# Attention outputs, second norm, gate and routing moved to earlier iterations, with a clear on Pool between transfers of rows

### What is the reference?

```python
x = x + xattn(layernorm(x), ctx, ctx, Wq, bq, Wk, bk, Wv, bv, Wo, bo)   # 16 heads, causal, softmax
x = x + ffn(layernorm(x), ...)

# ffn
logits = h @ gate_w.T
scores = sigmoid(logits)
sc = scores + gate_bias
group_scores = top_k(sc.reshape(-1, 8, 4), 2)[0].sum(-1)
gidx = top_k(group_scores, 4)[1]              # 4 of 8 groups stay
tki = top_k(masked, 8)[1]                     # 8 of 32 experts for each row
tkw = take_along_axis(scores, tki); tkw = tkw / (tkw.sum(-1) + 1e-20) * 2.5
routed = sum over the 8 experts of  w_down(silu(w_gate h) * (w_up h)) * weight
shared = silu(h @ sh_gate.T) * (h @ sh_up.T) @ sh_down.T
return routed + shared
```

### Which lines change?

The steps of a batch follow in fewer iterations: the residual of batch i-1 in iteration i (was i-2), turned rows and logits of batch i-2 in iteration i, routing, positions and destinations of a pair all in iteration 2p+4 (was 2p+6 and 2p+7). For that TensorE's projection moves ahead of the scores of the next batch; the projected outputs go to bank 6, where the values were, and `values` waits for the residual that has read them; the logits get columns of their own in bank 7. Pool writes all row numbers ahead (`xr` has a buffer for each batch) and sends batch B-3 after the scale of batch B (was B-5). Behind each transfer of the first ten batches Pool clears a tile `pause` of 176 columns that nothing reads.

```diff
--- before.py
+++ after.py
@@ -35,6 +35,7 @@
 EPS = 1e-5
 ROUTE_SCALE = 2.5
 CST = P + TG + BG
+LOGITS = D + KC * S
 MASKED = -1e30
 TAKEN = -3e38
 NOWHERE = -2e38
@@ -51,7 +52,7 @@
 RING = 12
 ROUNDS = TILES // RING
 LEVELS = T // P + 1
-XR = 8
+XR = NB
 YR = 4
 NSUM = 3
 NS = 2 * NG
@@ -152,6 +153,7 @@
         ve2 = tmp("ve2", [S, 4])
         rstd2 = tmp("rstd2", [S, 4])
         nmr2 = tmp("nmr2", [S, 4])
+        pause = tmp("pause", [S, 176])
         part.close()
         room = used[0] - before
         before = used[0]
@@ -206,7 +208,7 @@
 
         logit_psum = sem("logit_psum"); tanh_ready = sem("tanh_ready"); step = sem("routing_step")
         mask_ready = sem("mask_ready"); weights_ready = sem("weights_ready"); pos_psum = sem("pos_psum"); pos_ready = sem("pos_ready"); dest_ready = sem("dest_ready")
-        run_ready = sem("run_ready")
+        run_ready = sem("run_ready"); paused = sem("paused")
         rows_out = [sem(f"rows_out{i}") for i in range(XR)]
         count_psum = sem("count_psum"); pad_ready = sem("pad_ready"); pads_out = sem("pads_out"); pad_out0 = sem("pad_out0")
         tiles_ready = sem("tiles_ready"); begun_psum = sem("begun_psum"); begun_ready = sem("begun_ready")
@@ -350,10 +352,7 @@
             pool.iota(thresholds[:], [[P, LEVELS]], base=0, channel_multiplier=0,
                       allow_small_or_imprecise_dtypes=True).then_inc(tables_ready, 1)
 
-            def row_numbers(B):
-                if B >= XR:
-                    pool.wait_ge(rows_out[B % XR], 16 * TOPK * (B // XR))
-                pool.iota(xr[:, B % XR, ID:ID + 1].bitcast(I32), [[1, 1]], base=B, channel_multiplier=NB).then_inc(id_ready, 1)
+            def scale_of(B):
                 pool.wait_ge(var2_ready, B + 1)
                 pool.tensor_tensor(rstd2[:, B % 4:B % 4 + 1], ve2[:, B % 4:B % 4 + 1], minus_half[:, 0:1], ALU.pow).then_inc(rstd2_ready, 1)
 
@@ -362,15 +361,22 @@
                 for r in range(TOPK):
                     pool.indirect_dma_start(slots[:], bass.IndirectOffsetOnAxis(ap=dest[:, B % XR, r:r + 1], axis=0),
                                             xr[:, B % XR, :], None).then_inc(rows_out[B % XR], 16)
+                    if B < 10:
+
+                        if B or r:
+                            pool.wait_ge(paused, TOPK * B + r)
+                        pool.memset(pause[:], 0.0).then_inc(paused, 1)
 
             pool.wait_ge(xt_lo_ready, NG)
             pool.wait_ge(v_psum, 2 * NG)
             pool.wait_ge(q_psum, KC * NG)
             for B in range(NB):
-                row_numbers(B)
-                if B >= 5:
-                    rows_to_experts(B - 5)
-            for B in range(NB - 5, NB):
+                pool.iota(xr[:, B, ID:ID + 1].bitcast(I32), [[1, 1]], base=B, channel_multiplier=NB).then_inc(id_ready, 1)
+            for B in range(NB):
+                scale_of(B)
+                if B >= 3:
+                    rows_to_experts(B - 3)
+            for B in range(NB - 3, NB):
                 rows_to_experts(B)
 
             pool.wait_ge(zero_out, 16 * (2 * NSUM - 1))
@@ -438,19 +444,18 @@
                 a.activation(h_all[:, :, batch_cols(B)], ps[:, 7, D:D + KC * S].rearrange("p (k q) -> p k q", k=KC),
                              ACT.Copy).then_inc(ht_ready, 1)
 
-            def tanh_of_logits(B, bank, col):
+            def tanh_of_logits(B):
                 a.wait_ge(logit_psum, B + 1)
                 if B >= 4 and B % 2 == 0:
                     a.wait_ge(weights_ready, B // 2 - 1)
-                a.activation(th[:, B // 2 % 2, B % 2 * NE:(B % 2 + 1) * NE], ps[0:S, bank, col:col + NE], ACT.Tanh,
+                a.activation(th[:, B // 2 % 2, B % 2 * NE:(B % 2 + 1) * NE], ps[0:S, 7, LOGITS:LOGITS + NE], ACT.Tanh,
                              scale=0.5).then_inc(tanh_ready, 1)
 
             for i in range(NB):
                 exps(i, 0)
                 exps(i, 1)
-                if i >= 4:
-                    a.wait_ge(pt_psum, RG * i + 1)
-                    tanh_of_logits(i - 4, 4, TG)
+                if i >= 3:
+                    tanh_of_logits(i - 3)
                 turned_out(i, 0)
                 exps(i, 2)
                 turned_out(i, 1)
@@ -459,8 +464,7 @@
                 turned_out(i, 3)
                 if i >= 2:
                     second_norm(i - 2)
-                if i >= 3:
-                    rows_turned(i - 3)
+                    rows_turned(i - 2)
 
             def shared_tanh(n):
                 a.wait_ge(sg_psum, n + 1)
@@ -468,17 +472,15 @@
                     a.wait_ge(sy_psum, n - 1)
                 a.activation(sh_act[:, n % 2, :], ps[:, 4 * (n % 2), 0:TG], ACT.Tanh, scale=0.5).then_inc(sg_tanh, 1)
 
-            tanh_of_logits(12, 4, TG)
+            tanh_of_logits(13)
             second_norm(14)
-            rows_turned(13)
+            rows_turned(14)
             shared_tanh(0)
             second_norm(15)
-            tanh_of_logits(13, 4, TG)
-            rows_turned(14)
+            tanh_of_logits(14)
+            rows_turned(15)
             shared_tanh(1)
-            tanh_of_logits(14, 7, D + KC * S)
-            rows_turned(15)
-            tanh_of_logits(15, 7, D + KC * S)
+            tanh_of_logits(15)
             for n in range(2, NS1):
                 shared_tanh(n)
 
@@ -599,9 +601,7 @@
             def residual(B):
                 v.wait_ge(xb_ready, B // BG + 1)
                 v.wait_ge(proj_psum, B + 1)
-                if B >= 2:
-                    v.wait_ge(ht_ready, B - 1)
-                v.tensor_tensor(x_all[:, B, :], ps[0:S, 7, 0:D], x_all[:, B, :], ALU.add).then_inc(x1_ready, 1)
+                v.tensor_tensor(x_all[:, B, :], ps[0:S, 6, 0:D], x_all[:, B, :], ALU.add).then_inc(x1_ready, 1)
                 v.wait_ge(x1_ready, B + 1)
                 v.bn_stats(st2[:], x_all[:, B, :]).then_inc(st2_done, 1)
                 v.wait_ge(st2_done, B + 1)
@@ -689,19 +689,16 @@
             for i in range(NB):
                 maximum(i)
                 differences(i)
-                if i >= 2:
-                    residual(i - 2)
-                if i >= 6 and i % 2 == 0:
-                    route(i // 2 - 3)
+                if i >= 1:
+                    outputs_scaled(i - 1)
                 if i >= 2:
                     shift(i - 2)
                 if i >= 1:
-                    v.wait_ge(pv_psum, i)
-                    if i >= 7 and i % 2 == 1:
-                        positions_read((i - 7) // 2)
-                    outputs_scaled(i - 1)
-                if i >= 7 and i % 2 == 1:
-                    destinations((i - 7) // 2)
+                    residual(i - 1)
+                if i >= 4 and i % 2 == 0:
+                    route(i // 2 - 2)
+                    positions_read(i // 2 - 2)
+                    destinations(i // 2 - 2)
 
             def shared_gate(n):
                 s = n % 2
@@ -714,19 +711,15 @@
                 v.wait_ge(sy_psum, 2 * c + 2)
                 v.tensor_copy(y_sh[:, :, group_cols(c)], ps[:, 2:2 + KC, 0:TG]).then_inc(sy_ready, 1)
 
-            residual(14)
             outputs_scaled(15)
             shift(14)
-            route(5)
             residual(15)
+            route(6)
             shift(15)
             shared_gate(0)
-            positions_read(5)
-            destinations(5)
-            route(6)
-            shared_gate(1)
             positions_read(6)
             destinations(6)
+            shared_gate(1)
             route(7)
             positions_read(7)
             destinations(7)
@@ -872,10 +865,10 @@
                                         k_g[B // BG][rows, m, :, cols], start=False, stop=True, skip_group_check=True)
                 last.then_inc(score_psum, 1)
 
-            def logits(B, bank, col):
+            def logits(B):
                 t.wait_ge(ht_ready, B + 1)
                 for k in range(KC):
-                    last = t.matmul(ps[0:S, bank, col:col + NE], h_all[:, k, batch_cols(B)], wg[:, k, :], start=(k == 0),
+                    last = t.matmul(ps[0:S, 7, LOGITS:LOGITS + NE], h_all[:, k, batch_cols(B)], wg[:, k, :], start=(k == 0),
                                     stop=(k == KC - 1), skip_group_check=True)
                 last.then_inc(logit_psum, 1)
 
@@ -884,10 +877,6 @@
                 t.wait_ge(prob_ready, n + 1)
                 if n >= 2:
                     t.wait_ge(pt_ready, n - 1)
-                if r == 0 and B >= 4:
-                    logits(B - 4, 4, TG)
-                if r == 2 and B >= 4:
-                    t.wait_ge(tanh_ready, B - 3)
                 for j in range(4):
                     last = t.transpose(ps[0:S, 4 + r % 2, j * S:(j + 1) * S], prob[:, B % 2, r, j * S:(j + 1) * S], ident[0:S, 0:S])
                 last.then_inc(pt_psum, 1)
@@ -910,7 +899,7 @@
 
                 t.wait_ge(pt_ready, RG * (B + 1))
                 if B:
-                    t.wait_ge(ot_ready, B)
+                    t.wait_ge(x1_ready, B)
```

(41 more changed lines are left out.)

### Where does the old version spend its time?

How to read it: one execution, slowest core, us unless ns; L and a number is a source line. 1 busy time by engine, 2 the same in 40 slices (tenths; PEclk the granted TensorE clock), 3 DMA queues, 4 the chain that set the end, 5 groups by cost and what they waited for, 6 DMA issues and landing times.

```text
span 588.4 us, 11622 instructions
## 1 busy us (share of the span) xinstructions
PE 450.4 (77%) x3088; PEld 346.7 (59%) x3089; DVE 341.3 (58%) x1022; ACT 208.2 (35%) x610; POOL 370.8 (63%) x324
## 2 busy tenths in 40 slices
PE   1997887869759564750029999999999989999964
PEld 1995665656546442420028778768778768777633
DVE  5874989797686833840005556555555545555357
ACT  3452555344243321100004544434434443444300
POOL 6570000276776767677725888888888888888800
PEclk9997999577686766885559999999999999999995
DMA  6329331073263338289545877887888878874065
GB/s 207 97 93 332 133 135 30 17 251 95 83 227 99 87 88 284 73 201 245 145 130 96 140 137 138 143 147 136 145 141 143 137 133 143 144 128 86 4 232 212
DMA packets 64792, 82.94 MB, mean 141 GB/s; under 512 B 14272, under 2 KB 53824, under 8 KB 64756
## 3 DMA queue, kind: packets, MB, share of 16 engines
q1 hardware_dynamic: 35252, 52.14, 29.6%
q0 software_dynamic: 27200, 27.98, 27.8%
q10 hardware_dynamic: 2304, 2.37, 1.8%
HBM read 42.67 MB, written 43.93 MB: 147 GB/s over the span
## 4 chain that ended last, share of the span: by engine, by line
POOL 29%; issue 28%; DMA 16%; PE 13%; DVE 11%; ACT 1%; POOLq 1%; SPq 0%; DVEq 0%; ACTq 0%
POOL slots L363 21%; DMA sums<-ysb,tin 13%; POOL sums L383 5%; PE ps L817 4%; PE ps L1053 3%; DVE rden L621 2%; DVE prob L595 2%; DMA fin<-sums 2%; POOL rstd L358 1%; DVE nm L586 1%; PE ps L1067 1%; PE ps L1044 1%; DMA x_all<-x 1%; DVE xn L543 1%; ACT ysb L506 1%
## 5 line engine op out<-in xcount | busy, mean ns | idle before, releaser
L383 POOL DMA_INDIRECT sums<-ysb,tin x132 | 204.9, 1552 | 56.0 <-issue 32.7
L363 POOL DMA_INDIRECT slots<-xr,dest x128 | 127.3, 994 | 54.8 <-issue 36.7
L1053 PE MATMUL ps<-w_all,hts 128*128 x528 | 138.5, 385 | 7.1 <-issue 5.3
L754 DVE COPY hts<-ps 128x256 f32<-128x256 f32 x132 | 56.1, 425 | 112.9 <-PE ps L1044 111.6
L1053 PEld LDWEIGHTS ps<-w_all,hts 128*128 128x128 f32 x528 | 100.3, 192 | 24.8 <-issue 11.5
L506 ACT ACTIVATE ysb<-ps 128x256 f32<-128x256 f32 x132 | 50.8, 385 | 103.9 <-DMA sums<-ysb,tin 94.4
L1044 PE MATMUL ps<-cst,tin 128*128 128x128 f32 x264 | 51.7, 279 | 43.7 <-DMA tin<-slots 42.3
L1067 PE MATMUL ps<-w_all,ats 128*128 x264 | 84.2, 401 | 0.2 <-ACT ats L498 0.2
L1044 PEld LDWEIGHTS ps<-cst,tin 128*128 128x128 f32 x264 | 36.6, 143 | 61.5 <-issue 49.6
L492 ACT ACTIVATE opened_t<-ps 128x128 f32<-128x128 f32 x132 | 36.3, 275 | 76.4 <-PE ps L1053 75.7
L763 DVE SCALAR_TENSOR_TENSOR act_t<-opened_t,tin,ps 128x128 f32<-128x128 f32 x132 | 46.0, 348 | 20.9 <-DVE opened_t L758 20.9
(11 more groups left out here) (155 smaller groups left out, 650.6 us busy)
## 6 DMA issues: line engine op xcount, KB each, us to landing
tin<-slots SPq DMA_DIRECT2D x132, 144.5 KB, 2.6
w_all<-w_exp SPq DMA_DIRECT2D x3, 2304.0 KB, 11.1
fin<-sums SPq DMA_DIRECT2D x12, 400.0 KB
sums<-pad SPq DMA_DIRECT2D x2, 1664.0 KB, 8.4
w_all<-w_exp SPq DMA_DIRECT2D x1, 2688.0 KB, 12.0
slots<-pad SPq DMA_DIRECT2D x17, 144.5 KB, 2.4
slots<-pad ACTq DMA_DIRECT2D x16, 144.5 KB
sums<-ysb,tin POOLq DMA_INDIRECT x132
```

What stands on the lines that cost most here:

```text
L363: pool.indirect_dma_start(slots[:], bass.IndirectOffsetOnAxis(ap=dest[:, B % XR, r:r + 1], axis=0), xr[:, B % XR, :], None).then_inc(rows_ ...
L383: pool.indirect_dma_start(sums[j % NSUM][:], bass.IndirectOffsetOnAxis(ap=tin[:, j % RING, ID:ID + 1].bitcast(U32), axis=0), ysb[:, j % YR ...
L754: v.tensor_copy(hts[:, s % 2], ps[:, s % 2, 0:KC * P].rearrange("p (k t) -> p k t", k=KC)).then_inc(lt_ready, 1)
L1053: last = t.matmul(ps[:, 2 + s % 2, 0:2 * FI].rearrange("p (t n) -> p t n", t=2), hts[:, s % 2, k, :], w[:, k], start=(k == 0), stop=(k == ...
```

### How fast was the old version?

| | before |
|---|---|
| median of 3 runs | 593.11 us (592.62 to 594.62) |
| profiled execution, its own time | 590.39 us |
| span in the profile | 588.4 us |
| mean granted TensorE clock | 0.869 |
| PE / DVE / ACT / POOL busy | 450.4 / 341.3 / 208.2 / 370.8 us |
| chain that ended last | POOL 29%, issue 28%, DMA 16%, PE 13%, DVE 11% |
| of it, line L363 (transfers of rows to `slots`) | 21% |
| of it, `sums<-ysb,tin` (adding of the experts' rows) | 13% DMA, 5% POOL |

### What was expected?

Pool's transfers (98 + 127 + 67 = 292 us) stood against the loop's latency; with a pair of 26 us the last transfer came near 295 us, 3 to 4 earlier than before, giving 589.5 us, range 581 to 602.

### Faster or slower?

New time over old: 0.9832, so faster.

The changed kernel takes 582.95 us (median of 10 runs, 579.86 to 586.28), the kernel before 592.87 us (590.02 to 597.66, 10 runs) beside it: a ratio of 0.9832, 95% interval 0.9794 to 0.9871. The profiled executions span 580.9 and 588.4 us. Behind the stage in question hardly anything moved: from the start of the last transfer of rows to the end it is 290.9 us after (580.9 - 290.0) and 290.1 before (588.4 - 298.3).

The account below looks back on a forecast made before the run.

Parts of the forecast that it names:

- An earlier start, 15 us (113 to 98): Pool's first transfer: destinations three iterations earlier, an iteration growing from 7.5 to 8.7 us, so it starts near 98 us.
- Pool should hardly wait after that: Pool's stream of 128 transfers: from the first transfer near 98 us on, hardly any waiting for destinations.
- A clear costs about 0.22 us, eighty of them 17: Pool, first ten batches: memset of 176 columns some 0.24 us, partly under the 0.30 us gap; 0.22 each, 17 in all.
- A pair of iterations at 26 us: Loop's own latency per pair: about 24 us at the high clock, 30 at the low one, 26 expected, last transfer near 295.
- TensorE's clock rises, as it waits less long in one piece: TensorE in the stage: clock mixed before, 0.6 to 0.8 of full, expected higher, giving a pair of 26 us.
- The way to the other side (the clock stays low, a pair takes 28 us, 601 us): Loop's chain at low clock takes 28 us a pair, Pool starves, clears hide nothing, about 601 us; slower had chance 0.33.
- 67 for the last six batches: Pool's end of the stream: six batches at about 11.2 us with one wait, 67 us.

### Why was the prediction right, and what it had wrong?

The forecast was 589.5 us, faster, in a range of 581 to 602; the time is 583 us. The mechanism held, and the size was too small: 9.9 us were gained where about 3.6 had been forecast, 583 us lies 2 us above the lower bound, and faster had been given a chance of 0.53 only. The main cause of the gain: the first destinations are ready three iterations earlier, so that Pool's nearly unbroken work of sending rows, which ends the stage, starts at 101.1 instead of 113.6 us, 12.5 us sooner, and it runs for 188.9 us instead of 184.7. The last transfer starts 8.3 us sooner, and the span is 7.5 us shorter; the medians differ by 9.9. With all of the change kept but the transfers sent two batches later, the first one started at 123.5 us and the kernel took 598.92 us, 16 more. So the start of the stream sets the time, not the shorter way to the destinations as such.

- **An earlier start, 15 us (113 to 98).** Right in kind; in the trace 12.5 us, as an iteration without routing came to 8.3 to 9.9 us and not 8.7. Three profiles of kernels that are the same up to there (with no clears, with ten batches of them, with sixteen) have the first transfer at 98.6, 101.1 and 96.9 us, so 4 us of a single trace differ from execution to execution, and the medians are the better measure. The granted clock goes with it: in 64 to 84 us it was 0.91, 0.84 and 1.00, and the second to fourth iteration took 8.3, 9.9 and 9.9 us at 0.84 but 8.3 us each at 1.00.
- **Pool should hardly wait after that.** Right with the clears in the stream: behind the first transfer it waited 5.8 us for destinations, before 14.7 (18.0 less the first 3.3). Without the clears it waited 18.4 us, more than before, so the shorter way to the destinations did not feed Pool faster. A pair of batches took 25 us before, 25 after and 24.5 without clears. What the change did cut, up to the last batches, is the closed chain: VectorE's 19.8 us of waiting for the scale in 100 us went to none.
- **A clear costs about 0.22 us, eighty of them 17.** Mis-sized. From start to start a transfer with a clear takes 1.444 us, one without 1.293 us: 0.15 us each and 12 us in all, since the clear (0.26 us) shortens the gap from 0.30 to 0.19 us. And the count of Pool's work charged them to the stage, while they lay in slack: without them the kernel took 582.26 us, with them 582.95. The forecast itself was spared that error, as it went by the loop's pace. In the ledger of the stream, 12.1 us of clears less 8.9 us of waits make 3.2 of the 4.2 us by which it grew. Put into the kernel before alone, the eighty cost 14 us; 48 more, behind the last six batches of the changed kernel, cost 6.9 us.
- **A pair of iterations at 26 us.** This is the largest of the terms that made the forecast too high. The last transfer was forecast near 295 us (98, five pairs of 26, and 67 for the last six batches) and seen at 290. The five pairs took 124.6 us (101.10 to 225.68) and not 130, the last six batches 64.3 and not 67, and the start was 3.1 us later than forecast: 5.4 and 2.7 less, 3.1 more. The other 1.5 us or so between 589.5 and 583 lie in no term of the stage.
- **TensorE's clock rises, as it waits less long in one piece.** Right for the stage as a whole, but by little. From 50 to 300 us the granted clock went from 0.74 to 0.77. In 101 to 201 us it went from 0.71 to 0.79: more time at 2.4 and less at 1.2 GHz. TensorE's longest wait there, before the projection or the turned probabilities, fell from 6.2 to 4.6 us. In 64 to 84 us, ahead of the first transfer, it fell from 1.00 to 0.84. With the transfers sent two batches later it was 0.78 in 101 to 201 us and the kernel was no faster than before, so the clock alone does not bring the gain. No run held all else fixed and changed the clock, so how much of the gain hangs on it stays open. In the timelines a projection ends in 1.1 us at the high clock and 2.0 at the low one.
- **The way to the other side (the clock stays low, a pair takes 28 us, 601 us)** did not come; a pair took 25 us.

The loop's latency, which I saw rightly as the new limit, I then judged wrongly in detail. With TensorE's projection put back behind the scores of the next batch I expected 598 to 606 us, and 578.76 us was measured. The step that failed there: I added the scores to VectorE's wait in each iteration. In the iterations with routing they fit under the 1.8 us in which VectorE computes `ot`, for which the projection waits anyway, and VectorE's wait for the projection stayed at 1.20 us. In the others VectorE had waited for both all along, 14.0 us in four such iterations with the projection ahead of the scores and 13.7 with it behind them.

The Trainium skill, Perfetto Trace Analysis, section "DMA Instruction — SWDGE (GPSIMD)", says that the profiled end of a DMA issued by GpSimd is the end of making its descriptors, not of moving the data. The trace agrees: a transfer occupies Pool 0.99 us and lands 2.8 us or more after its issue. In this kernel the next transfer starts on Pool 1.29 to 1.44 us after the one before, ahead of that landing, and only the landing of the last, 2.95 us, stands in the chain of waits. So the 128 transfers bound the stage through Pool's own time.

### What carries over to other kernels?

Where an engine works through a queue that ends a stage with hardly a gap, ask when its first piece can start, and whether any piece waits for something that itself waits for that engine; a closed chain like that lets no idle time be used. A cost put on such an engine must be weighed where it falls: the same 80 clears cost 14 us in the closed chain and nothing beside a slower loop, and 48 more cost 6.9 us at the end of the queue, where the two engines waited for each other again. Before charging reordered work to a path, look for the wait of its engine that it can fill, and ask whether the engine behind needs both pieces in any case.

### What did the runs show of the hardware?

A small clear between two indirect transfers on Pool costs little more than half of its own length, 0.15 of 0.26 us, since the gap before the next transfer shrinks from 0.30 to 0.19 us. Spacing the transfers out changed neither the length of VectorE's instructions (the reciprocal of 128x200 took 1400 ns with clears and 1395 without) nor the granted clock (0.79 and 0.79). The landing after issue was 2.9 us in the median in both, while before the change it was 3.8; as the kernel before with clears shows 2.9 and so does the changed one without them, its cause stays open.
